# Scattering the last tile's token rows from 53 partitions in a GNN and mixture-of-experts kernel

## The diff under test

The last tile's two scatters name only partitions 0 to 52, for the slots and for the rows. The two GpSimd operations that made the spare slots are left out, and so are the VectorE operation that put them in place of the unused partitions' slots, the tensor `spare`, and the 256 spare rows of `xs_dram`. The counts that other engines wait for on the semaphore `iota` go from 10 to 8.

```diff
-        xs_dram = nc.dram_tensor("xs_dram", (NE * REGION + PAIR + TOPK * P, XW), F32, kind="Internal").ap()
+        xs_dram = nc.dram_tensor("xs_dram", (NE * REGION + PAIR, XW), F32, kind="Internal").ap()
...
-        spare = later([TOPK], F32)
...
-            g.iota(spare, [[P, TOPK]], base=NE * REGION + PAIR, channel_multiplier=1,
-                   allow_small_or_imprecise_dtypes=True).then_inc(S["iota"], 1)
-            pool.wait_ge(S["iota"], 7)
-            g.affine_select(out=spare, in_=spare, compare_op=ALU.is_ge, fill=0.0, base=-LAST,
-                            pattern=[[0, TOPK]], channel_multiplier=1).then_inc(S["iota"], 1)
...
+                n = LAST if t == NT - 1 else P
                 for k in range(TOPK):
                     g.indirect_dma_start(xs_dram, bass.IndirectOffsetOnAxis(
-                        ap=slots[:, t * TOPK + k:t * TOPK + k + 1], axis=0),
-                        tok[t % KEPT], None).then_inc(scattered[t % 2], 16)
+                        ap=slots[0:n, t * TOPK + k:t * TOPK + k + 1], axis=0),
+                        tok[t % KEPT][0:n, :], None).then_inc(scattered[t % 2], 16)
...
-            dve.wait_ge(S["iota"], 10)
+            dve.wait_ge(S["iota"], 8)
...
-                if j == NB - 1:
-                    at = (IN_BATCH[j] - 1) * TOPK
-                    link(v.scalar_tensor_tensor(slot_f[:, at:at + TOPK], slot_f[:, at:at + TOPK], node[:, LAST_AT:LAST_AT + 1],
-                                                spare, ALU.mult, ALU.add))
...
-            pe.wait_ge(S["iota"], 10)
+            pe.wait_ge(S["iota"], 8)
```

## The program it belongs to

```python
x = x + gnn(layernorm(x), edge_index, ...)          # x is 3125 x 256
tokens = layernorm(x)
probs = softmax(tokens @ router_w.T)
rw, re = top_k(probs, 2)
rw = rw / rw.sum(-1)
out = tokens
for e in range(8):
    h = gelu(tokens @ w1[e] + b1[e])
    out = out + combine[:, e:e + 1] * (h @ w2[e] + b2[e])
x = x + out
```

## Baseline

| what | value |
|---|---|
| time, median of 3 runs | 599.67 us |
| lowest and highest | 598.3, 600.64 us |
| profiled execution: own time | 599.33 us |
| profiled execution: span | 597.6 us |
| granted TensorE clock, mean over the span | 0.976 |
| POOL busy | 183.4 us, 31% |

### One profiled run, no edit

How to read it: one execution, slowest core, us unless ns; L and a number is a source line. 1 busy time by engine, 2 the same in 40 slices (tenths; PEclk the granted TensorE clock), 3 DMA queues, 4 the chain that set the end, 5 groups by cost and what they waited for, 6 DMA issues and landing times.

```text
span 597.6 us, 11447 instructions
## 1 busy us (share of the span) xinstructions
PE 553.0 (93%) x3022; PEld 332.1 (56%) x3023; DVE 362.6 (61%) x1218; ACT 223.3 (37%) x422; POOL 183.4 (31%) x180
## 2 busy tenths in 40 slices
PE   5989989999999999999899999999991299999996
PEld 3445545555555555555445555555551188888885
DVE  5997657667667667665255767667678234444443
ACT  5656844443443443453100100000000145555554
POOL 3750000000000000000040143444457237788887
PEclk9999999999999999999999999999996599999999
DMA  8421121111111111111652236673332747787775
GB/s 260 137 78 57 55 62 45 37 54 44 36 54 45 36 54 45 36 54 36 171 162 79 60 114 216 203 246 109 116 126 99 232 81 122 131 145 126 120 125 89
DMA packets 64343, 61.24 MB, mean 102 GB/s; under 512 B 11281, under 2 KB 62334, under 8 KB 64302
## 3 DMA queue, kind: packets, MB, share of 16 engines
q1 hardware_dynamic: 47422, 44.84, 25.2%
q0 software_dynamic: 11200, 14.40, 12.9%
q10 hardware_dynamic: 5680, 1.49, 1.1%
HBM read 32.34 MB, written 29.30 MB: 103 GB/s over the span
## 4 chain that ended last, share of the span: by engine, by line
PE 67%; DVE 10%; issue 8%; DMA 7%; POOL 4%; SPq 1%; ACT 1%; DVEq 0%; POOLq 0%; ACTq 0%
PE bank L1276 22%; PE counts_ps L1418 8%; PE bank L1429 8%; PE counts_ps L647 7%; PE bank L1266 7%; PE bank L1191 6%; PE counts_ps L1276 4%; POOL xs_dram L578 3%; DMA rows<-in_x 2%; PE counts_ps L1409 2%; DMA y<-y_dram 2%; POOL stat L571 1%; PE bank L1181 1%; PE bank L1259 1%; DMA xs_dram<-w,onehots 1%
## 5 line engine op out<-in xcount | busy, mean ns | idle before, releaser
L1276 PE MATMUL bank<-y,adj 128*128 128x512 f16 x625 | 154.7, 379 | 0.4 <-ACT zt L1486 0.4
L1276 PE MATMUL counts_ps<-y,adj 128*128 128x512 f16 x625 | 144.1, 379 | 2.0 <-DMA y<-y_dram 2.0
L654 ACT ACTIVATE adj<-counts_ps 128x1000 f32 (+1 forms) x80 | 80.2, 1005 | 61.1 <-PE counts_ps L647 61.1
L620 POOL DMA_INDIRECT out<-adj x56 | 88.3, 1576 | 40.0 <-ACT adj L1619 19.9
L1276 PEld LDWEIGHTS counts_ps<-y,adj 128*128 128x128 f16 x625 | 60.6, 101 | 64.7 <-DMA y<-y_dram 4.0
L1276 PEld LDWEIGHTS bank<-y,adj 128*128 128x128 f16 x625 | 57.9, 97 | 59.5 <-issue 13.7
L555 POOL IOTA onehots<- 128x8 int32 x1 | 0.1, 143 | 232.0 <-PE counts_ps L647 232.0
L1418 PE MATMUL counts_ps<-adj 128*128 128x256 f32 x240 | 58.6, 388 | 0.0
L647 PEld LDWEIGHTS counts_ps<-onehots 125*128 125x128 f16 x640 | 41.0, 98 | 27.1 <-ACT adj L654 11.0
L1583 ACT ACTIVATE rows<-bank 128x256 f32<-128x256 f32 x25 | 9.6, 384 | 122.5 <-PE bank L1350 122.5
L633 DVE TENSOR_TENSOR onehots<-iota,lo_t 125x1024 f16<-125x1024 f16 x80 | 54.6, 682 | 0.3 <-DVE rdeg L903 0.2
(11 more groups left out here) (233 smaller groups left out, 635.0 us busy)
## 6 DMA issues: line engine op xcount, KB each, us to landing
adj<-xs_dram SPq DMA_DIRECT2D x31, 264.0 KB
rows<-z_dram SPq DMA_DIRECT2D x49, 128.0 KB, 2.1
z_dram<-zt SPq DMA_DIRECT2D x36, 128.0 KB, 1.7
adj<-in_L_ffn_w SPq DMA_DIRECT2D x16, 256.0 KB, 3.2
rows<-in_x SPq DMA_DIRECT2D x24, 128.0 KB
out<-yo SPq DMA_DIRECT2D x24, 128.0 KB
y_dram<-yo SPq DMA_DIRECT2D x23, 128.0 KB, 1.7
y<-y_dram SPq DMA_DIRECT2D x4, 640.0 KB, 6.6
```

What stands on the lines that cost most here:

```text
L620: g.indirect_dma_start(out, bass.IndirectOffsetOnAxis(ap=ids[u][:, h:h + 1], axis=0), ye[u][:, h, :], None, bounds_check=N - 1, oob_is_err ...
L654: nc.scalar.activation(adj[:, :, bass.ds(at, GW * WD)].rearrange("p b (h d) -> p b h d", d=WD), counts_ps[:, 2 * (group % 2):2 * (group % ...
L1276: last = te.matmul(to, adj[:, b, t * P:(t + 1) * P], y[:, b, :], start=(b == 0), stop=(b == NT - 1))
```

## Expected

TensorE's aggregation was taken to pace the third phase, then the padding to end the wait for the first load. Only 0.2 us for less DMA traffic counted: 599.67 - 0.2, about 599.5 us, range 597.4 to 601.2 us.

## Measured

The kernel now needs 0.66% more time.

The changed kernel takes 602.87 us (median of 7 runs, 601.5 to 604.96) against 599.58 us before (median of 7, 598.3 to 600.64): a ratio of 1.0066 with a 95% interval of [1.0046, 1.0086]. It is slower by about 3.3 to 4 us.

The account below looks back on a forecast made before the run.

Parts of the forecast that it names:

- What paces the third phase: Third phase until the last tile is normalised: TensorE's aggregation sets the pace, so about 0.35 us of earlier start gains nothing.
- The last batch's scatters start 0.26 us earlier: Between the last batch's counts and slots: VectorE loses one operation, so GpSimd's last four scatters start about 0.26 us earlier.
- None of the three is what ends the wait: First load of sorted rows: it waits for the padding, landing at 471.84 us, not for anything the change's three effects touch.
- The slack of 1 us: Before the first load: last scatter lands at about 470.7 us, padding at 471.84 us, so about 1 us absorbs the gain.
- 158 KB less beside the padding, worth 0.2 to 0.5 us: Last tile's two scatters: moving 158 KB less on the shared DMA engines gains an estimated 0.2 us, at most 0.5 us.
- The rival: Last tile's scatters: uneven spread or slower generation lands them after the padding, costing 1 to 2 us; slower by over 0.5%: 0.04.
- The range: Whole kernel time: 597.4 to 601.2 us around 599.5 us, said to be mostly the scatter of the runs.

## Afterwards

### Why the prediction was wrong

The main cause is this: 53 is a prime number of rows, so each of the last tile's two scatters went through one DMA engine instead of 16. The trace of the changed kernel has 26 packets of four rows and 2 of one row for the two scatters, each with 15 tiny packets beside it, where two scatters of 128 rows are 64 packets of four rows. With the scatters cut to 53 partitions and every removed operation kept, the kernel took 603.1 us against 599.0 us (ratio 1.0064), as much as the whole change (1.0066). With one partition more, 54, it took 599.22 us against 599.38 us.

Point by point:

- **What paces the third phase** (said to be TensorE, so that the two GpSimd operations at its head are worth nothing): nothing measured speaks against it. The edit of the scatter alone and the whole change lose the same within their intervals, so the removal of all three operations brought nothing that can be seen.
- **The last batch's scatters start 0.26 us earlier.** In the two traces the first of them is issued 464.39 - 458.20 = 6.19 us after the last logits' copy, against 463.01 - 456.68 = 6.33 us before. That is 0.14 us, and the longer issue of the first short scatter takes more than it back.
- **"None of the three is what ends the wait"** is the step that failed. The prediction let the last scatter land 2.9 us after its issue, the median of all 50 scatters, and found about 1 us of slack under the padding. The changed scatter landed 7.63 us after its issue: 4.5 us to its first packet of rows, 2.6 us for the 14 packets on one engine, 0.5 us to the landing. It was issued at 468.81 us, 0.6 us late because the one ahead took GpSimd 1.58 us instead of 0.96 us, and landed at 476.44 us. The load behind it went out 18.42 us after the last logits, against 15.31 us before.
- **The slack of 1 us** came of two errors that partly cancel. The 2.9 us run from the start of an issue, at 466.81 us, and not from its end, at 467.77 us, so the median gives 469.7 us and not 470.7 us. And the median is the wrong figure for a scatter beside the padding: in the trace of before, the view of the DMA engines for 463 to 472 us has 4.7 us for the last two. Taken one by one they are 5.1 and 4.3 us, so the last landed at 466.81 + 4.3 = 471.1 us, with 0.7 us of slack under the padding's 471.84 us:

```profile
xs_dram<-w,onehots POOLq DMA_INDIRECT x2, 4.7
```

- **158 KB less beside the padding, worth 0.2 to 0.5 us.** No gain is seen, though 0.2 us is too small to be seen. With 64 partitions, which saves 135 KB (2 x 64 x 1056 B) and deals the rows evenly, the kernel took 598.97 us against 599.0 us, with an interval of about 0.8 us to each side. And with 53 the fewer bytes went to fewer engines: what counts is the engine with the most left to do.
- **The rival** (53 partitions spread unevenly over the engines or are generated by a slower path, 1 to 2 us, about 601.2 us) had the right mechanism with too small a price and too small a chance. It took the worst landing of a 128-row scatter, 5.2 us, as the yardstick; a train of 14 packets on one engine, most of them 0.16 us long, behind a start 4.5 us after the issue, is none of those. How steep the price is shows with 127 partitions: 609.11 us against 599.0 us, with a landing of 12.44 us.
- **The range** ended at 601.2 us, the price of that rival, and the median is 602.87 us.

The loss does not hang on the order either. With the last tile's slow scatters put ahead of the tile before it, the kernel still took 603.48 us against 599.0 us, and the padding, last to land, took 8.70 us instead of 4.31 us. An engine that carries 53 rows owes its share of the padding too, so a scatter that comes earlier makes the padding later. The changed kernel shows the same: its last piece of padding took 7.7 us, where before none took more than 4.3 us, and landed at about 476 us, just ahead of the last scatter. Fifteen of the sixteen packets that end this piece had come by 473.31 us, the last came at 475.46 us. With the padding as late as that, a last scatter that landed sooner would have gained no more than about 0.4 us.

The expert phase behind the load adds a little in the profiles: from the load to the end of the span it is 597.6 - 471.99 = 125.6 us before and 603.2 - 476.62 = 126.6 us after (126.5 us with 53 partitions alone, 124.4 us with 64, 125.1 us with 54). The granted clock rises from 0.5 to 1.0 (1.2 to 2.4 GHz) at 480.7 us before and at 485.8 us after the change, 8.7 and 9.2 us behind the load; TensorE had been back at work since 474.8 and 479.3 us. Stretches of before, then of after (stretch: us, busy us of each engine, clock, DMA share, GB/s):

```profile
480.00:482.00 2.00, 2.00 (x11) 1.63 (x10) 0.36 (x2) 0.98 (x3) 0.00 (x0) 0.83 0.20 71
482.00:484.00 2.00, 2.00 (x11) 1.76 (x10) 0.59 (x7) 1.18 (x3) 0.00 (x0) 1.00 0.15 19
```

```profile
484.00:486.00 2.00, 2.00 (x9) 1.62 (x8) 0.00 (x0) 0.56 (x2) 0.00 (x0) 0.56 0.37 120
486.00:488.00 2.00, 2.00 (x11) 1.77 (x10) 0.94 (x7) 0.87 (x3) 0.00 (x0) 1.00 0.00 0
```

The rise is not tied to the load by a fixed time: with 64 and 54 partitions it came 6.3 and 6.2 us behind the load, at 478.3 and 477.8 us, and there the rest was shortest. So a part of the 1 us may be the clock; how much stays open.

### What to carry to other kernels

Before cutting a DMA down to the rows that are needed, look at how the number of rows divides: here 54, 64 and 128 rows cost the same, 53 cost 4 us and 127 cost 10 us. A few useless rows that make the number divide well are cheaper than none. And price a changed transfer by the engine with the most to do in the stretch where it runs, not by its bytes or by the median landing of its siblings.

### What the runs showed of the hardware

- A scatter whose rows go to one engine also costs GpSimd more: 0.96 us for 128 rows on 16 engines, 1.58 us for 53 and 2.57 us for 127 rows on one. The other 15 engines get a packet of 16 B for each packet of four rows (390 in two scatters of 53 rows, 930 in two of 127).
- Its rows also start later: with 53 rows the first packet came 4.5 us after the issue for both scatters of the changed kernel, and 4.9 and 3.7 us after it with the scatter's edit alone. The same two scatters with 128 rows, in the kernel before, began 3.9 and about 3.0 us after their issue.
- An engine that is behind holds back the other queues' transfers that have a share on it. In the changed kernel the slowest piece of padding took 7.7 us instead of 4.3 us, and 8.70 us with the last tile's scatters put ahead of the tile before it; there, from 473.0 to 474.67 us, packets of three queues followed one another end to end.
- 54 rows were dealt to nine engines as four rows and two rows each (18 packets of 4224 B and 18 of 2112 B for two scatters), and the kernel took 599.22 us against 599.38 us.
